# A decoder layer on eight cores: the columns of q and k loaded ahead of v, and one transposition of the Hadamard product moved from TensorE to DMA

**Profiler page.** How to read it: one execution, slowest core, us unless ns; L and a number is a source line. 1 busy time by engine, 2 the same in 40 slices (tenths; PEclk the granted TensorE clock), 3 DMA queues, 4 the chain that set the end, 5 groups by cost and what they waited for, 6 DMA issues and landing times.

```text
span 144.2 us, 3285 instructions; the slowest of 8 cores (141.7 to 144.2 us)
## 1 busy us (share of the span) xinstructions
PE 133.8 (93%) x1234; PEld 106.4 (74%) x1234; DVE 107.0 (74%) x218; ACT 101.4 (70%) x184; POOL 2.8 (2%) x10
## 2 busy tenths in 40 slices
...
GB/s 135 221 322 309 314 288 361 329 316 348 345 329 193 2 0 0 45 377 60 0 0 0 141 382 68 0 2 41 370 177 5 0 0 5 0 0 5 0 69 77
DMA packets 5054, 20.32 MB, mean 141 GB/s; under 512 B 816, under 2 KB 1072, under 8 KB 3376
## 3 DMA queue, kind: packets, MB, share of 16 engines
...
## 4 chain that ended last, share of the span: by engine, by line
PE 81%; DMA 5%; DVE 4%; issue 3%; ACT 3%; SPq 1%; POOLq 0%; POOL 0%; ACTq 0%; DVEq 0%
PE banks L974 10%; PE banks L922 8%; PE banks L848 6%; PE banks L850 6%; PE banks L849 6%; PE banks L996 5%; PE banks L950 5%; PE banks L986 5%; PE banks L960 5%; PE banks L909 5%; DMA w_raw<-w_qk 5%; PE banks L932 4%; PE banks L912 3%; PE banks L890 2%; PE banks L886 2%
## 5 line engine op out<-in xcount | busy, mean ns | idle before, releaser
L510 ACT ACTIVATE exps<-banks,neg_max 128x512 f32<-128x512 f32 (+1 forms) x32 | 18.2, 580 | 7.8 <-DVE neg_max L680 7.8
L680 DVE TENSOR_REDUCE neg_max<-banks 128x2 f32<-128x1024 f32 (+1 forms) x16 | 14.7, 953 | 7.1 <-PE banks L912 7.1
L922 PE MATMUL banks<-ident,exps 128*128 128x128 f32 x96 | 13.4, 276 | 0.6 <-ACT exps L510 0.6
L848 PE MATMUL banks<-xT_lo,wqkv_hi 128*128 128x512 f32 (+1 forms) x32 | 12.1, 377 | 2.0 <-DVE wqkv_lo L590 2.0
L922 PEld LDWEIGHTS banks<-ident,exps 128*128 128x128 f32 x96 | 10.8, 140 | 3.2 <-issue 2.8
L590 DVE TENSOR_TENSOR wqkv_lo<-w_raw,wqkv_hi 128x512 fp32r<-128x512 f32 (+1 forms) x8 | 7.6, 957 | 6.4 <-ACT wqkv_hi L462 5.5
L850 PE MATMUL banks<-xT_hi,wqkv_hi 128*128 128x512 f32 (+1 forms) x32 | 11.0, 343 | 0.0
L849 PE MATMUL banks<-xT_hi,wqkv_lo 128*128 128x512 f32 (+1 forms) x32 | 10.9, 340 | 0.0
L996 PE MATMUL banks<-hadamards,y1T 128*128 128x128 f32 x64 | 8.5, 279 | 0.3 <-ACT y1T L564 0.3
L863 PE MATMUL banks<-ones 128*128 128x128 f32 x40 | 7.8, 372 | 1.1 <-DVE ones L597 1.1
L848 PEld LDWEIGHTS banks<-xT_lo,wqkv_hi 128*128 128x128 f32 x32 | 6.0, 189 | 3.6 <-DVE wqkv_lo L590 2.5
...
## 6 DMA issues: line engine op xcount, KB each, us to landing
...
x_raw<-x_T SPq DMA_DIRECT2D x4, 256.0 KB, 8.3
w_raw<-w_v SPq DMA_DIRECT2D x4, 256.0 KB, 8.4
...
```

The source lines that it names most:

```text
L510: act.activation(exps[s][:, j, :], src[:, 0:Q if s == 0 else T], ACT.Exp, bias=neg_max[:, g, s, j:j + 1], accum_out=sums_of[:, g, s, j:j + ...
L680: dve.tensor_reduce(neg_max[:, g, s, j - 1:j + 1], every_bank[:, QUAD[j - 1]:QUAD[j] + 1, 0:Q if s == 0 else T], AX_X, ALU.max, negate=Tru ...
L848: pe.matmul(out, lhs[0], rhs[1], start=start, stop=False)
L922: ins = pe.transpose(out[:, at:at + P], exps[s][:, j, pos * P:(pos + 1) * P], ident[:])
```

**Old kernel.**

- time, median of 3 runs: 146.57 us (146.03 to 146.59)
- the profiled execution: 146.0 us
- its span on the slowest core: 144.2 us (the cores: 141.7 to 144.2)
- TensorE products busy: 133.8 us, 93% of the span
- VectorE busy: 107.0 us, 74%
- ScalarE busy: 101.4 us, 70%
- chain that ended last: TensorE 81%, DMA 5%, VectorE 4%, issue 3%, ScalarE 3%

**Task.**

```python
x = layernorm(x + attn(x, w_qkv, w_o))              # causal, 16 heads of 32, D = 512, T = 512
x = layernorm(x + x @ softmax(energy(ctx, Wq, Wk)).T)  # energy of the 512 context rows, C = 256
x = layernorm(x + ffn(x))

def ffn(x):                                         # weights ternary, by the mean of their absolutes
    gate, up = bitlinear(x, w_gate), bitlinear(x, w_up)    # rows quantized to 8 bits, 512 -> 2048
    inner = silu(gate) * up
    return bitlinear(fwht(inner), w_down)                  # Hadamard transform over 2048, 2048 -> 512
```

**Modification.** The DMA queue loads x and the q and k columns of all four chunks, then the identity and the masks, then the v columns. Per chunk k 0, q 0, k 1 and q 1 are accumulated; v follows, tile by tile, in whole products. The second run of `warm` products has eight instead of five.

In slot 0, `h1` becomes one product per 512 columns with H128 as the stationary operand, so that its result is already turned; it is written to memory as it stands, and 16 DMAs, each of eight partitions of 8 KB spread over 128 partitions of 512 bytes, replace the four steps `t2` (16 transpositions) and their copies. They are issued after all four parts of `h1` of slot 0 have been copied out. The rows of `w_down` and the matrix H16 are permuted to suit. Slot 1 keeps its transpositions, with another order of columns.

The sum of the absolutes is added up by four one-column products instead of one of four columns and a reduction. The factors of the quantization are formed with fewer small VectorE operations. The order of all steps, their banks and the choice of the copying engine (`DVE_TURNS`) are new.

```diff
-WARM = (10, 5, 5)
+WARM = (10, 8, 5)
...
-    c[:, H16:H16 + P] = np.kron(hadamard(FT), np.eye(P // FT))
+    c[:, H16:H16 + P] = np.kron(np.eye(P // FT), hadamard(FT))
...
-    do(("warm", 0), ("x_split", 0), ("wv_split", 0), ("w_split", 0), at(M0, "v", 0, parts=4)[0:1])
-    do(at(M1, "v", 1, parts=4)[0:1], at(S0, "v", 2, parts=4)[0:1], at(S1, "v", 3, parts=4)[0:1])
-    do(at(O0, "k", 0, parts=4)[0:1], at(O1, "q", 0, parts=4)[0:1], ("warm", 1), ("x_split", 1), ("wv_split", 1))
-    do(("w_split", 1), at(M0, "v", 0, parts=4)[1:2], at(M1, "v", 1, parts=4)[1:2], at(S0, "v", 2, parts=4)[1:2])
-    do(at(S1, "v", 3, parts=4)[1:2], at(O0, "k", 0, parts=4)[1:2], at(O1, "q", 0, parts=4)[1:2], ("warm", 2))
-    do(at(M1, "v", 1, parts=4)[2:3], at(M0, "v", 0, parts=4)[2:3], ("wv_split", 2), ("x_split", 2), ("w_split", 2))
-    do(at(O0, "k", 0, parts=4)[2:3], ("wv_split", 3), at(S1, "v", 3, parts=4)[2:3], ("x_split", 3), ("w_split", 3))
-    do(at(M0, "v", 0, parts=4)[3:4], at(M1, "v", 1, parts=4)[3:4], at(S1, "v", 3, parts=4)[3:4], ("masks",))
-    do(at(O1, "q", 0, parts=4)[2:4], ("q_out", 0), at(O0, "k", 0, parts=4)[3:4], ("k_out", 0), at(S1, "q", 1))
...
+    do(("warm", 0), ("x_split", 0), ("w_split", 0), at(O0, "k", 0, parts=4)[0:1], at(O1, "q", 0, parts=4)[0:1])
+    do(at(S0, "k", 1, parts=4)[0:1], at(S1, "q", 1, parts=4)[0:1], ("warm", 1), ("x_split", 1), ("w_split", 1))
+    do(at(O0, "k", 0, parts=4)[1:2], at(O1, "q", 0, parts=4)[1:2], at(S0, "k", 1, parts=4)[1:2])
+    do(at(S1, "q", 1, parts=4)[1:2], ("warm", 2), at(O0, "k", 0, parts=4)[2:3], ("x_split", 2), ("w_split", 2))
+    do(("x_split", 3), at(S0, "k", 1, parts=4)[2:3], ("w_split", 3), ("v_split", 0), at(O1, "q", 0, parts=4)[2:3])
+    do(at(S1, "q", 1, parts=4)[2:4], ("q_out", 1), at(O1, "q", 0, parts=4)[3:4], ("masks",), ("v_split", 1))
+    do(("q_out", 0), at(S0, "k", 1, parts=4)[3:4], at(O0, "k", 0, parts=4)[3:4], ("v_split", 2), ("v_split", 3))
+    do(("k_out", 1), at(O1, "v", 0), ("k_out", 0), at(M1, "ms", 0, 1, 3), at(W1, "ms", 0, 1, 1), at(M0, "ms", 0, 1, 2))
...
+    do(("abs", 2, 3), at(O0, "h1", 0, 3), ("inner", 1, 0), ("scaled", 1, 2), at(S0, "up", 1, 1), at(O1, "total", 2))
+    do(("silu", 1, 1), at(W0, "gate", 1, 3), ("inner", 1, 1), at(M1, "up", 1, 2), ("scaled", 1, 3), ("silu", 1, 2))
+    do(("scale", 2), ("inner", 1, 2), at(S1, "h1", 1, 0), ("t_round", 2, 0), ("silu", 1, 3), at(O0, "h1", 1, 1))
+    do(at(W0, "up", 1, 3), ("inner", 1, 3), ("t_round", 2, 1), ("t_clip", 2, 0), ("t_round", 2, 2), at(S0, "h2", 0, 0))
+    do(("t_clip", 2, 1), ("y_max", 0, 0), at(S1, "h1", 1, 2), at(O1, "h1", 1, 3), ("t_round", 2, 3))
+    do(at(O0, "h2", 0, 1), at(S1, "h2", 0, 2), ("y_max", 0, 1), ("y_max", 0, 2), at(W1, "h2", 0, 3))
+    do(at(W0, "t2", 1, 0), at(O1, "t2", 1, 1), ("y_max", 0, 3), ("y_scale", 0), ("t_clip", 2, 2), ("y_max", 1, 0))
+    do(at(M0, "h2", 1, 0), ("y_round", 0, 1), ("y_round", 0, 0), ("t_clip", 2, 3), at(M1, "t2", 1, 2))
+    do(("y_cast", 0, 0), ("y_cast", 0, 1), ("y_round", 0, 3), at(O0, "h2", 1, 1), at(S0, "t2", 1, 3))
+    do(at(O1, "h2", 1, 2), ("y_round", 0, 2), at(M1, "yT", 0, 0), ("y_max", 1, 1), ("y_max", 1, 2), ("y_cast", 0, 2))
+    do(("y_max", 1, 3), at(W1, "h2", 1, 3), at(S1, "yT", 0, 1), at(S0, "yT", 0, 2), ("y_scale", 1), ("y_round", 1, 0))
+    do(at(W0, "down", 0, 0, parts=4)[0:1], at(M1, "down", 0, 1, parts=4)[0:2], at(W0, "down", 0, 0, parts=4)[1:2])
...
+    shuffled = mem.at("shuffled", mem.QK, [P, FT, P], F32)
...
                 sp.dma_start(x_raw[:, c, :], io["x_T"][c]).then_inc(x_loaded[c], 16)
+                sp.dma_start(w_raw[:, c, 0:2 * D], io["w_qk"][c]).then_inc(w_loaded[c], 16)
+                if c == KD - 2:
+                    sp.dma_start(ident[:], io["ident"]).then_inc(consts_loaded, 16)
+            sp.dma_start(masks_raw[:], io["masks"]).then_inc(masks_loaded, 16)
+            for c in range(KD):
                 sp.dma_start(w_raw[:, c, 2 * D:], io["w_v"][c]).then_inc(wv_loaded[c], 16)
-                sp.dma_start(w_raw[:, c, 0:2 * D], io["w_qk"][c]).then_inc(w_loaded[c], 16)
-            sp.dma_start(ident[:], io["ident"]).then_inc(consts_loaded, 16)
             sp.dma_start(wx_raw[:], io["wx"]).then_inc(ctx_loaded, 16)
             sp.dma_start(ctx_raw[:], io["ctx_T"]).then_inc(ctx_loaded, 16)
             sp.dma_start(bias[:, 0:1], io["bq"]).then_inc(bias_loaded, 16)
             sp.dma_start(bias[:, 1:2], io["bk"]).then_inc(bias_loaded, 16)
-            sp.dma_start(masks_raw[:], io["masks"]).then_inc(masks_loaded, 16)
...
+            for n in range(NS):
+                wait_emptied(sp, ("h1", 0, n))
+            for n in range(NS):
+                for b in range(4 * n, 4 * n + 4):
+                    sp.dma_start(shuffled[:, b, :], y1[0][b * (P // FT):(b + 1) * (P // FT), :]).then_inc(shuffle_landed[n], 16)
...
-                    act.copy(y1[s][:].rearrange("p (b t j) -> p t b j", b=FT, t=FT)[:, 4 * n:4 * n + 4],
-                             src[:, :].rearrange("p (t b j) -> p t b j", t=4, b=FT)).then_inc(emptied[bank], 1)
+                    if s == 0:
+                        act.copy(y1[0][:, n * 512:(n + 1) * 512], src[:, :]).then_inc(emptied[bank], 1)
+                    else:
+                        act.copy(y1[1][:].rearrange("p (b j t) -> p t b j", b=FT, t=FT)[:, 4 * n:4 * n + 4],
+                                 src[:, :].rearrange("p (t b j) -> p t b j", t=4, b=FT)).then_inc(emptied[bank], 1)
...
-                    dve.tensor_reduce(m, ps[at][:, 0:4], AX_X, ALU.add).then_inc(emptied[at], 1)
+                    link(dve.tensor_scalar(m, ps[at][:, 0:1], 1.0 / (FF * D), Q_EPS, ALU.mult, ALU.max))
+                    dve.reciprocal(w_scale[:, k:k + 1], m).then_inc(scale_ready, 1)
+                    dve.tensor_scalar(mean_part[:, k:k + 1], ps[at][:, 0:1], 1.0 / (FF * D * QB), Q_EPS / QB,
+                                      ALU.mult, ALU.max).then_inc(emptied[at], 1)
+                    dve.wait_ge(scale_ready, k + 1)
                     wait_emptied(dve, ("total", k))
-                    link(dve.tensor_scalar(m, m, 1.0 / (FF * D), Q_EPS, ALU.mult, ALU.max))
-                    dve.reciprocal(w_scale[:, k:k + 1], m).then_inc(scale_ready, 1)
-                    dve.wait_ge(scale_ready, k + 1)
...
-                    link(dve.tensor_scalar(c(1), c(1), QB, None, ALU.mult))
-                    link(dve.reciprocal(c(2), c(1)))
-                    link(dve.tensor_scalar(c(3), c(2), w_inv[:, 0:1], None, ALU.mult))
-                    dve.tensor_scalar(factor_diag[:, s, :], ident[:], c(3), None, ALU.mult).then_inc(factor_ready, 1)
-                    link(dve.tensor_scalar(c(4), c(2), w_inv[:, 1:2], FWHT_SCALE, ALU.mult, ALU.mult))
+                    dve.tensor_scalar(factor_diag[:, s, :], ident[:], c(0), mean_part[:, 0:1], ALU.mult, ALU.mult).then_inc(factor_ready, 1)
+                    link(dve.tensor_scalar(c(4), c(0), mean_part[:, 1:2], FWHT_SCALE, ALU.mult, ALU.mult))
...
-                    link(dve.tensor_scalar(c(6), c(6), QB, None, ALU.mult))
-                    link(dve.reciprocal(c(8), c(6)))
-                    link(dve.tensor_scalar(c(8), c(8), w_inv[:, 2:3], None, ALU.mult))
+                    link(dve.tensor_scalar(c(8), c(5), mean_part[:, 2:3], None, ALU.mult))
...
-                    if g == 0 and s == 0:
+                    if g == 0:
...
-                    ins = pe.matmul(out[:, 0:4], ones[:], abs_sum[:, k, :], start=True, stop=True)
+                    for q in range(4):
+                        ins = pe.matmul(out[:, 0:1], ones[:], abs_sum[:, k, q:q + 1], start=q == 0, stop=q == 3)
...
-                    for j in range(4):
-                        ins = pe.matmul(out[:, j * P:(j + 1) * P], innerT[:, n, j * P:(j + 1) * P], h128, start=True, stop=True)
+                    if s == 0:
+                        ins = pe.matmul(out[:, :], h128, innerT[:, n, :], start=True, stop=True)
+                    else:
+                        for j in range(4):
+                            ins = pe.matmul(out[:, j * P:(j + 1) * P], innerT[:, n, j * P:(j + 1) * P], h128, start=True, stop=True)
...
-                    wait_emptied(pe, ("t2", s, n))
+                    if s == 0:
+                        pe.wait_ge(shuffle_landed[n], 64)
+                    else:
+                        wait_emptied(pe, ("t2", s, n))
                     for j in range(4):
-                        ins = pe.matmul(out[:, j * P:(j + 1) * P], y1T[:, n % 2, j * P:(j + 1) * P], h16, start=True, stop=True)
+                        turned = shuffled[:, 4 * n + j, :] if s == 0 else y1T[:, n % 2, j * P:(j + 1) * P]
+                        ins = pe.matmul(out[:, j * P:(j + 1) * P], turned, h16, start=True, stop=True)
...
-    down = np.asarray(L0_ffn_w_down).T.reshape(FT, FT, P // FT, D).transpose(1, 0, 2, 3).reshape(FF, D)
+    down = np.asarray(L0_ffn_w_down).T.reshape(FT, FT, P // FT, D).transpose(1, 2, 0, 3).reshape(FF, D)
```

(80 more changed lines are left out.)

4 lines of the change are left out of this document (2 added, 2 removed).

**Estimate beforehand.** TensorE was taken to bound the kernel. Some 1.0 us less work on it and 0.7 us from the load stage made 1.7 us, less 0.3 us for a DMA wait: 145.2 us predicted, range 142.2 to 150.5 us.

**Effect.** Run time went up by 6.1%.

The changed kernel takes 155.31 us (median of 4 runs, 154.99 to 155.72) against 146.58 us: 1.061 times, 95% interval 1.0578 to 1.0641. It is 6.1% slower, above the range that was forecast.

What follows compares the result with a forecast made beforehand.

Steps and rivals of the forecast that it cites:

- That TensorE bounds the kernel, and that time off it or waits on it reach the end: Whole kernel: TensorE products busy 133.8 of 144.2 us; in the stages touched, TensorE time saved or waited reaches the end.
- The work taken off TensorE: Slot 0: four transposition steps removed save 1.76 us, four h1 steps as 512-column products save 0.36 us.
- The sums: Sum of absolutes (L945), two records in 0.12 us becoming eight: about 0.36 us more in each of three places, 1.1 us.
- The load stage: Start: q and k products begin about 1 us earlier than 10.71 us; 0.7 us kept, as TensorE waits between chunks.
- The wait on the turning DMAs: Slot 0, ahead of h2: 0.3 us lost; 16 issues and a landing, some 9 us, about match the TensorE work placed between.
- The other side that was named: Turning DMAs at 0.8 us each, reading only eight partitions: h2 stalls some 6 us, about 151 us; slower overall given 0.33.

**Why the prediction was wrong.**

The forecast was 145.2 us, a gain of 1.4 us, with a range of 142.2 to 150.5 us; the kernel went from 146.58 to 155.31 us. The main cause is the turn of slot 0 by DMA: with the turn left out the changed kernel took 148.35 us, so the DMAs cost 7.0 us, and what they take off TensorE is 1.76 us of transpositions. With slot 0 turned on TensorE again, in the new order, the kernel took 152.62 us, 2.7 us less than with the DMAs. The second cause is the load stage: put alone into the kernel before it cost 4.4 us (150.79 against 146.34 us), of which 1.16 us is a wait for a copy that the changed kernel does not have.

- **That TensorE bounds the kernel, and that time off it or waits on it reach the end: right.** With the new load stage alone in the kernel before, a lag of 4.3 us at the first scores came out as 4.4 us at the end.
- **The work taken off TensorE: right for the transpositions, not for `h1`.** The four transposition steps of slot 0 (1.76 us) are gone. The forecast took 0.36 us less for the four `h1` steps of slot 0 as 512-column products, from 0.95 us for a step that stood alone; they took 3.61 us against 3.69 us, 0.1 us less.
- **The sums: mis-sized.** The forecast took 1.1 us for three sums of eight records, from two records in 0.12 us. The trace shows 0.81, 0.81 and 0.86 us, 2.1 us more than before in all, which eats the saving: the eight records take some 0.10 us each, not the 0.06 us each that two records had suggested. In the time this is not shown: with one product per sum, three quarters of the sum left out, the kernel took 154.52 us, and the intervals overlap.
- **The load stage: wrong sign.** The forecast let q and k start 1 us earlier and kept 0.7 us as a gain. They did start earlier, at 9.31 instead of 10.71 us on the slowest cores. But before, v's first chunk had given TensorE 12 products between 5.71 and 8.5 us, while the q and k columns were still on their way. With v last, TensorE stood idle for 4.07 us up to 9.31 us (before, for 2.04 us up to 10.71 us), and from there to 15.8 us its mean granted clock was 0.57 (before, 0.61 from 10.7 to 14.2 us); the first 512-column products started 0.43 us apart, not 0.23. At the first scores 18 products of 0.23 us were missing, 4.1 us, for 1.1 us of time gained: 3.0 us behind. On the median core the scores start no earlier than before, and the lag is the whole 4.1 us. The step that failed is that I compared when q and k start, not how much TensorE has done by a given point.
- **The wait on the turning DMAs: 0.3 us forecast, 7.0 us measured.** This is the step that failed by most. The forecast priced 16 issues at 0.42 us, that of a load at the start, and a landing at 2.1 us, that of a store of the result. Here an issue took 0.79 us, and the last DMA landed 3.3 us after its issue. The trace of the kernel before showed that 0.42 us does not hold in a row: the eighth to the twelfth load there took 0.59 to 0.74 us to issue. TensorE waited 4.46 us ahead of the four `h2` steps. Then the granted clock stood at 0.50, and two `h2` and two transposition steps took about twice as long, 2.7 us more. The forecast had no term for the clock.
- **The other side that was named** (0.8 us a DMA because it reads only eight partitions, a stall of 6 us, 151 us) was the case that came, but it named the cause only in part. With the DMAs reading 128 partitions the issue fell to 0.59 us, not to 0.42, and the landing to 1.9 us. Its time was too low mainly because it still counted the load stage as a gain of 0.7 us, where 3.0 us were lost, and the sums at half their size. That its stall of 6 us comes near the measured 7.0 us is partly luck: the waits were 4.46 us, and the rest is the clock, for which it had no term.

The spans add up but for 1.4 us. At 120.2 us, ahead of the first `h2`, the changed kernel is 3.6 us behind the kernel before at the same state of the work: 3.0 us of load stage and 2.1 us of sums, less 0.1 us for `h1`, and less 1.4 us that the count does not place. TensorE had waits of 0.6 and 0.5 us before, at 65 and 94 us, that are gone, and has one of 0.3 us that is new; no run tests the rest of the new order and the shorter VectorE chains by themselves. From there the DMAs add 4.46 and 2.7 us, and the transpositions not done take off 1.76 us. That makes 9.0 us; the spans differ by 8.9 us (144.2 and 153.1).

The trace agrees: 3.3 us from issue to landing, and 1.9 us, about the fixed cost alone, with 128 partitions. The DMAs followed one another every 0.83 us, less than the estimated 1.2 us, and each landed later than the next ones were issued: several were under way at once, so the estimate for one DMA does not give their pace.

What stays open: the old load stage put into the changed kernel took 157.14 us, slower still, because v then no longer filled the attention stage, so the share of the load stage in the changed kernel itself (3.0 us) is counted from the trace and not shown by a run. What holds the issue at 0.59 us with 128 partitions is not shown either; the loads of the kernel before, which also came to 0.59 to 0.74 us once seven others had been issued, may point to the number of DMAs under way, but no run varies it.
